# Expert tiles of two half-full experts: 64-slot groups, expert weights stationary, results turned once

**Profiler page.** How to read it: one execution, slowest core, us unless ns; L and a number is a source line. 1 busy time by engine, 2 the same in 40 slices (tenths; PEclk the granted TensorE clock), 3 DMA queues, 4 the chain that set the end, 5 groups by cost and what they waited for, 6 DMA issues and landing times.

```text
span 987.3 us, 33896 instructions
## 1 busy us (share of the span) xinstructions
PE 888.0 (90%) x13160; PEld 638.1 (65%) x13160; DVE 799.0 (81%) x2394; ACT 687.8 (70%) x1187; POOL 737.7 (75%) x690
## 2 busy tenths in 40 slices
PE   5889999999999869899977999999999976799994
PEld 3566777767676656567753666767777765477673
DVE  6789898888889887877755889898888888776773
ACT  6688888888877537667754777867777753566662
POOL 6779989889887836676664989878877874467772
PEclk9999999999999989999997999999999998799997
DMA  5201011010030001122111000000000000112232
GB/s 155 70 19 44 3 45 46 2 45 3 2 104 7 2 13 34 57 48 92 39 45 38 3 3 2 14 3 3 13 3 2 14 2 11 39 45 52 93 70 83
DMA packets 21118, 33.79 MB, mean 34 GB/s; under 512 B 4578, under 2 KB 10466, under 8 KB 20964
## 3 DMA queue, kind: packets, MB, share of 16 engines
q1 hardware_dynamic: 14544, 19.29, 6.3%
q0 software_dynamic: 5888, 12.07, 4.8%
q10 hardware_dynamic: 532, 0.27, 0.1%
HBM read 22.44 MB, written 9.18 MB: 32 GB/s over the span
## 4 chain that ended last, share of the span: by engine, by line
PE 64%; DVE 20%; ACT 5%; issue 5%; POOL 3%; DMA 1%; SPq 0%; POOLq 0%; DVEq 0%; ACTq 0%
PE ps L1582 9%; PE ps L1771 8%; PE ps L1584 8%; PE ps L1583 8%; DVE arena L1244 5%; PE ps L2006 4%; PE ps L1801 4%; PE ps L1737 3%; PE ps L1802 3%; PE ps L1803 3%; PE ps L1811 2%; PE ps L2019 2%; PE ps L2018 2%; PE ps L1748 2%; PE ps L2020 2%
## 5 line engine op out<-in xcount | busy, mean ns | idle before, releaser
L735 POOL TENSOR_TENSOR arena<-arena 128x1024 f16<-128x1024 f32 x190 | 345.1, 1816 | 97.7 <-ACT arena L928 86.9
L920 ACT ACTIVATE arena<-ps,lift 128x1024 f32<-128x1024 f32 (+1 forms) x192 | 186.7, 973 | 87.2 <-PE ps L1781 82.9
L1244 DVE CUSTOM_DVE_ANT_0 arena<-ps,mask_qk 128x512 bf16<-128x512 f32 (+3 forms) x512 | 224.4, 485 | 23.8 <-PE ps L1737 22.7
L1771 PE MATMUL ps<-arena 64*128 64x512 f16 (+3 forms) x1536 | 149.3, 300 | 9.4 <-ACT arena L920 6.1
L782 POOL DMA_INDIRECT arena<-x_rows,arena x92 | 90.0, 978 | 68.9 <-PE ps L1981 37.1
L1801 PE MATMUL ps<-arena 128*128 128x65 f16 x1280 | 132.3, 197 | 0.7 <-DVE arena L1268 0.7
L1802 PE MATMUL ps<-arena 128*128 128x64 f16 x1280 | 131.7, 194 | 0.0
L1803 PE MATMUL ps<-arena 128*128 128x65 f16 x1280 | 131.4, 194 | 0.0
L1801 PEld LDWEIGHTS ps<-arena 128*128 128x128 f16 x1280 | 118.1, 98 | 9.0 <-DVE arena L1268 0.9
L790 POOL DMA_INDIRECT y_rows<-arena x92 | 91.7, 997 | 40.4 <-issue 24.0
L1802 PEld LDWEIGHTS ps<-arena 128*128 128x128 f16 x1280 | 118.6, 99 | 0.2 <-issue 0.2
(11 more groups left out here) (269 smaller groups left out, 2745.4 us busy)
## 6 DMA issues: line engine op xcount, KB each, us to landing
stage<-in_L_ffn_W SPq DMA_DIRECT2D x4, 1024.0 KB, 5.3
arena<-y_rows SPq DMA_DIRECT2D x16, 256.0 KB, 3.5
x_rows<-XN SPq DMA_DIRECT2D x8, 256.0 KB, 2.1
arena<-x_rows,arena POOLq DMA_INDIRECT x92, 2.6
y_rows<-arena POOLq DMA_INDIRECT x92, 2.3
stage<-in_L_attn_Wkv SPq DMA_DIRECT2D x2, 512.0 KB, 6.6
out_x<-X SPq DMA_DIRECT2D x4, 256.0 KB, 2.5
X<-in_L_attn_tokens SPq DMA_DIRECT2D x3, 256.0 KB, 5.2
```

What stands on the lines that cost most here:

```text
L735: g.tensor_tensor(PL[:, b, :, cols], P32[:, :, cols], PH[:, b, :, cols], ALU.subtract).then_inc(s_pl, 1)
L920: a_.activation(P32[:, :, UNIT_AT[u]:UNIT_AT[u] + UNIT_W[u]], ps[:, 4:6, 0:UNIT_W[u]], ACT.Exp, bias=lift[:]).then_inc(s_ex_p, 1)
L1244: v_.tensor_tensor_reduce(masked[:, x, 0:w], ps[:, 2 + x, at:at + w], mask_qk[:, CH - w:CH], 1.0, NEG, ALU.add, ALU.max, accum_out=MX[:, i ...
L1771: mm(ps[:, 4 + x, at:at + w], keys, queries, start=(n_ == 0 and part == 0), stop=False)
```

**Starting point.**

| | before |
|---|---|
| time, median of 3 runs | 988.96 us |
| profiled execution: its time / span in the profile | 989.09 us / 987.3 us |
| mean granted TensorE clock | 0.972 |
| busy share: TensorE / its weight load / VectorE / ScalarE / GpSimd | 90% / 65% / 81% / 70% / 75% |
| TensorE matmul instructions | 13160 |
| TensorE share of the chain that ended last | 64% |
| issue share of that chain | 5% |

**Computes.**

```python
def _L1_ffn_ref(X, Wg, bg, W1, W2, W3):
    B, T, D = (1, 128, 128)
    E, S, H = (8, 2, 512)
    logits = jnp.einsum('btd,de->bte', X, Wg) + bg
    topv, topi = jax.lax.top_k(logits, S)
    w = jax.nn.softmax(topv, axis=-1)
    xs = X[:, :, None, :] * w[..., None]
    out = X
    for e in range(E):
        h = jax.nn.silu(jnp.einsum('btsd,dh->btsh', xs, W1[e])) * jnp.einsum('btsd,dh->btsh', xs, W3[e])
        y = jnp.einsum('btsh,hd->btsd', h, W2[e])
        mask = (topi == e)[..., None]
        out = out + jnp.where(mask, y, 0.0).sum(axis=2)
    return out
...
x = x + 0.5 * _L1_ffn_ref(_layernorm(x, axis=-1), ...)
```

**Patch.** Experts now begin at multiples of 64 slots. A tile still has 128 slots, but its two halves of 64 may belong to two experts, and each half has its own offset. That makes 20 tiles a half, 80 in all. Offsets are loaded for four tiles (eight registers) at a time. In the up and down products the expert weights become the stationary operand, in blocks of 128 x 128, and 64 token columns move; up thereby leaves the hidden units on partitions, so the four transposes of the gated product go, and the result comes out turned and is transposed back once, after a copy on VectorE. The routing weight is applied to the gathered rows on ScalarE. Two more stages are in the pipeline (lags 0 to 5), and the interleaved work is tied to the new tile count.

```diff
     HNT = NT // PARTS
     HCH = NCH // PARTS
-    HT = (TOPK * TOK // PARTS + EXPERTS * (P - 1)) // P
+    SUB = P // 2
+    SUBS = (TOPK * TOK // PARTS + EXPERTS * (SUB - 1)) // SUB
+    HT = (SUBS + 1) // 2
     ETILES = PARTS * HT
...
-        TLAGS = (0, 1, 2, 3)
+        TLAGS = (0, 1, 2, 3, 4, 5)
...
-                        pool.wait_ge(s_t_ps, ETILES * m + t - XRING + 1)
+                        pool.wait_ge(s_xs, ETILES * m + t - XRING + 1)
...
+                def scaled(t, w):
+                    if t % HT == 0:
+                        act.wait_ge(s_r_weight, PARTS * m + t // HT + 1)
+                    act.wait_ge(s_xg_in[t % XRING], moved(m, t % XRING, t + 1))
+                    if t >= 2:
+                        act.wait_ge(s_t_ps, w - 1)
+                    a_.activation(XS[:, t % 2, :], XG[:, t % XRING, :], ACT.Copy, scale=wup[:, t:t + 1]).then_inc(s_xs, 1)
+
                 def token_high(t, w):
                     act.wait_ge(s_t_ps, w + 1)
                     if t >= 2:
@@ -1062,27 +1076,25 @@
                     a_.activation(XTt[:, t % 2, 0], ps[:, 0, 0:P], ACT.Copy).then_inc(s_t_hi, 1)
 
                 def gate(t, w):
-                    if t % HT == 0:
-                        act.wait_ge(s_r_weight, PARTS * m + t // HT + 1)
                     act.wait_ge(s_a_ps, w + 1)
                     if t >= 2:
                         act.wait_ge(s_g32_rdy, w - 1)
-                    a_.activation(SA[:, t % 2, :], ps[:, 1, :], ACT.Silu, scale=wup[:, t:t + 1]).then_inc(s_a_sb, 1)
+                    a_.activation(SA[:, t % 2, :], ps[:, 1, :], ACT.Silu, scale=1.0 / W_UP).then_inc(s_a_sb, 1)
 
                 def product_high(t, w):
-                    act.wait_ge(s_gt_ps, w + 1)
+                    act.wait_ge(s_g32_rdy, w + 1)
                     if t >= GRING:
                         act.wait_ge(s_y_ps, w - GRING + 1)
-                    a_.activation(GH[:, t % GRING].rearrange("p a b -> p (a b)"), ps[:, 3 + t % 2, :], ACT.Copy
+                    a_.activation(GH[:, t % GRING].rearrange("p a b -> p (a b)"), G32[:, t % 2, :], ACT.Copy
                                   ).then_inc(s_g_hi, 1)
 
                 def result(t, w):
                     k = t % YRING
-                    act.wait_ge(s_y_ps, w + 1)
+                    act.wait_ge(s_yb_ps, w + 1)
                     if t >= YRING:
                         act.wait_ge(s_y_out[k], moved(m, k, t))
-                    a_.activation(YS[:, k, :], ps[:, 5, 0:D], ACT.Copy, scale=0.5 / W_UP).then_inc(s_y_sb, 1)
-                run_tiles(m, (token_high, gate, product_high, result), carried)
+                    a_.activation(YS[:, k, :], ps[:, 3, 0:D], ACT.Copy, scale=0.5 / W_UP).then_inc(s_y_sb, 1)
+                run_tiles(m, (scaled, token_high, gate, product_high, None, result), carried)
...
-                step(v_.tensor_scalar(cnt_i[:, 1, :], cnt_i[:, 0, :], int(math.log2(P)), None, ALU.logical_shift_right))
+                step(v_.tensor_scalar(cnt_i[:, 1, :], cnt_i[:, 0, :], int(math.log2(SUB)), None, ALU.logical_shift_right))
...
-                step(v_.tensor_scalar(cnt[:, 3, :], cnt[:, 3, :], float(P), None, ALU.mult))
+                step(v_.tensor_scalar(cnt[:, 3, :], cnt[:, 3, :], float(SUB), None, ALU.mult))
...
+                n_ = 2 * HT
+                at = slice(n_ * h, n_ * (h + 1))
+                step(v_.tensor_tensor(tile_e8, tile_no[:].unsqueeze(2).broadcast_to([P, n_, EXPERTS]),
+                                      cnt[:, 2, :].unsqueeze(1).broadcast_to([P, n_, EXPERTS]), ALU.is_ge))
+                step(v_.tensor_reduce(tile_e[:, 0, 0:n_], tile_e8, AX.X, ALU.add))
+                step(v_.tensor_scalar(tile_e[:, 1, 0:n_], tile_e[:, 0, 0:n_], float(EXPERTS - 1), float(H),
                                       ALU.min, ALU.mult))
-                v_.tensor_copy(tile_ei[:, at], tile_e[:, 1, 0:HT]).then_inc(s_r_tile, 1)
+                v_.tensor_copy(tile_ei[:, at], tile_e[:, 1, 0:n_]).then_inc(s_r_tile, 1)
...
                 def product(t, w):
-                    if t % HT == 0:
-                        dve.wait_ge(s_r_weight, PARTS * m + t // HT + 1)
                     dve.wait_ge(s_a_sb, w + 1)
                     dve.wait_ge(s_b_ps, w + 1)
                     if t >= 2:
-                        dve.wait_ge(s_gt_ps, w - 1)
-                    v_.scalar_tensor_tensor(G32[:, t % 2, :], ps[:, 2, :], wup[:, t:t + 1], SA[:, t % 2, :], ALU.mult,
+                        dve.wait_ge(s_g_lo, w - 1)
+                    v_.scalar_tensor_tensor(G32[:, t % 2, :], ps[:, 2, :], 1.0 / W_UP, SA[:, t % 2, :], ALU.mult,
                                             ALU.mult).then_inc(s_g32_rdy, 1)
 
                 def product_low(t, w):
                     g = t % GRING
                     dve.wait_ge(s_g_hi, w + 1)
-                    v_.tensor_tensor(GL[:, g].rearrange("p a b -> p (a b)"), ps[:, 3 + t % 2, :],
+                    v_.tensor_tensor(GL[:, g].rearrange("p a b -> p (a b)"), G32[:, t % 2, :],
                                      GH[:, g].rearrange("p a b -> p (a b)"), ALU.subtract).then_inc(s_g_lo, 1)
-                run_tiles(m, (token_low, product, product_low, None), carried)
+
+                def result_rows(t, w):
+                    dve.wait_ge(s_y_ps, w + 1)
+                    if t >= 2:
+                        dve.wait_ge(s_yb_ps, w - 1)
+                    v_.tensor_copy(YT[:, t % 2, :], ps[:, 5, 0:P]).then_inc(s_yt_sb, 1)
+                run_tiles(m, (None, token_low, product, product_low, result_rows, None), carried)
...
                 def load_offsets(t):
 
                     _, at = nc.values_load_multi_w_load_instructions(
-                        tile_ei[0:1, t:min(t + 8, HT * (t // HT + 1))], engines=(mybir.EngineType.PE,), min_val=0,
+                        tile_ei[0:1, 2 * t:2 * min(t + 4, HT * (t // HT + 1))], engines=(mybir.EngineType.PE,), min_val=0,
                         max_val=(EXPERTS - 1) * H,
                         skip_runtime_bounds_check_because="VectorE clamps the expert to the last one before it scales")
                     offsets.extend(at)
                 load_offsets(0)
 
                 def turned_token(t, w):
-                    pe.wait_ge(s_xg_in[t % XRING], moved(m, t % XRING, t + 1))
+                    pe.wait_ge(s_xs, w + 1)
                     if t >= 1:
                         pe.wait_ge(s_t_lo, w)
-                    nc.tensor.transpose(ps[:, 0, 0:P], XG[:, t % XRING, :], ident[:]).then_inc(s_t_ps, 1)
+                    nc.tensor.transpose(ps[:, 0, 0:P], XS[:, t % 2, :], ident[:]).then_inc(s_t_ps, 1)
 
                 def up(t, w):
-                    k, e = t % 2, offsets[t]
+                    k = t % 2
                     pe.wait_ge(s_t_lo, w + 1)
                     if t >= 1:
                         pe.wait_ge(s_a_sb, w)
-                    split_mm(ps[:, 1, :], XTt[:, k, 0], XTt[:, k, 1], E1h[:].rearrange("p e h -> p (e h)")[:, ds(e, H)],
-                             E1l[:].rearrange("p e h -> p (e h)")[:, ds(e, H)], s_a_ps)
-                    if t >= 1:
-                        pe.wait_ge(s_g32_rdy, w)
-                    split_mm(ps[:, 2, :], XTt[:, k, 0], XTt[:, k, 1], E3h[:].rearrange("p e h -> p (e h)")[:, ds(e, H)],
-                             E3l[:].rearrange("p e h -> p (e h)")[:, ds(e, H)], s_b_ps)
-                    if t % HT % 8 == 5 and t % HT + 3 < HT:
+                    for bank, wh, wl, inc in ((1, E1h, E1l, s_a_ps), (2, E3h, E3l, s_b_ps)):
+                        if bank == 2 and t >= 1:
+                            pe.wait_ge(s_g32_rdy, w)
+                        for x in range(2):
+                            e = offsets[2 * t + x]
+                            rows = slice(x * SUB, (x + 1) * SUB)
+                            for f in range(HB):
+                                at = ds(e + f * P, P)
+                                ins_ = split_mm(ps[:, bank, f * P + x * SUB:f * P + (x + 1) * SUB],
+                                                wh[:].rearrange("p e h -> p (e h)")[:, at],
+                                                wl[:].rearrange("p e h -> p (e h)")[:, at],
+                                                XTt[:, k, 0, rows], XTt[:, k, 1, rows])
+                        ins_.then_inc(inc, 1)
+                    if t % HT % 4 == 1 and t % HT + 3 < HT:
                         load_offsets(t + 3)
                     if t == HT - 1:
                         pe.wait_ge(s_r_tile, PARTS * m + 2)
                         load_offsets(HT)
 
-                def turned_product(t, w):
-                    k = t % 2
-                    pe.wait_ge(s_g32_rdy, w + 1)
-                    if t >= 2:
-                        pe.wait_ge(s_g_lo, w - 1)
-                    for f in range(HB):
-                        ins_ = nc.tensor.transpose(ps[:, 3 + k, f * P:(f + 1) * P], G32[:, k, f * P:(f + 1) * P], ident[:])
-                    ins_.then_inc(s_gt_ps, 1)
-
```

(80 more changed lines are left out.)

**After the run.** Run time went up by 26.3%.

The changed kernel takes 1249.25 us, median of 8 runs (1247.16 to 1251.3), against 989.3 us before (988.47 to 991.12, 8 runs). The ratio is 1.2626, with a 95% interval of 1.2612 to 1.264: 260 us slower. The profiled execution has a span of 1244.9 us.

What follows compares the result with a forecast made beforehand. TensorE was taken to bound the expert stages: forty tiles of 5.9 us make 236 us in place of 124, about +224 us for both stages; with some 20 us of waits hidden, about +200 us, so 1190 us, range 1070 to 1270 us.

Steps and rivals of the forecast that it cites:

- The issue rate: TensorE, expert stages: three matmuls with register addresses take 0.23 us once nothing hides issue, read after an offset load.
- the tile: New expert-stage tile: 5.9 us, from twenty-four threes at 5.5 us, two transposes and a quarter of an offset load.
- two transposes: TensorE, each new expert tile: two transposes take 0.2 us.
- a quarter of an offset load: Each new expert tile: its share of one offset load every 4 tiles, 0.2 us.
- forty tiles: Each expert stage after the change: forty tiles take 236 us in place of 124 us.
- the base: Old time of each expert stage, taken as 124 us from the second stage's window of 46 tiles.
- The credit of 20 us for waits in the stage heads: Heads of the two expert stages: some 20 us of waits on routing get hidden under the slower tiles.
- The other side: Expert stages: register addresses cost nothing extra, tile about 2.6 us, 12 tiles saved, about 960 us; faster given 0.15.

**Why the prediction was right, and what it mis-sized.**

The forecast was a slowdown to 1190 us, with 1070 to 1270 us as the range; the measured time is 1249.25 us.

**The main cause.** The kernel became slower because it makes 48 weight addresses a tile in place of 12, with instructions that stand in TensorE's own queue between its matmuls, and its matmuls of 64 columns are too short to hide them. With all addresses fixed in the program, and the offset loads gone with them, the changed kernel took 963.94 us in place of 1249.25: 285 us. The same edit in the kernel before gave 8.7 us (980.63 in place of 989.3). So the 260 us split: without address work the new layout is 16.7 us faster than the old one (963.94 against 980.63), and the address work costs it 285.3 us where it cost the old one 8.7. Divided over 3840 calculations, the 285 us are at most 0.074 us each; the trace shows two of them lengthening three matmuls from 0.09 to 0.23 us, 0.07 us each. The 20 offset loads are the smaller part of it: with the loads kept and half of the addresses fixed the kernel took 1038.67 us (one run), so the loads and the other half of the addresses together cost 75 us there. By the trace nearly every load keeps the queue for 0.65 us, some 13 us for all twenty (an estimate; no run removed the loads alone).

**The issue rate, taken from one place of the kernel before, held.** One product in high and low parts is three matmuls with two new addresses, here a three. After an offset load, two threes of the old down product had taken 0.46 us, and I read 0.23 us a three from that as what they cost when nothing hides them. The changed kernel runs most of its threes at 0.22 to 0.24 us. It was no luck that one place gave the rate: the trace of the kernel before has the address instructions there (910.06, 910.18, 910.30) 0.11 to 0.12 us apart, and that of the changed kernel at a median of 0.113 us. The hint was a few irregular rows right behind a gap: where an engine has lost its lead, its next instructions show what issue costs, and everywhere else they show the array.

The Trainium skill, page "TensorE: Matmul & The Clock Gate", section "Wait — 56ns, not 53.3ns?", states that the sequencer keeps its own clock whatever the array does. This case's runs agree: a three takes 0.23 us at a granted clock of 0.93, of 0.50, and of 1.00 with a further matmul added after every three. The same section gives a floor of about 25 ns from start to start for small matmuls; fixed addresses here give 0.03 us.

**The size was 59 us short, and errors on both sides of the sum made it so.** First, the tile: forecast 5.9 us (24 threes 5.5, two transposes 0.2, a quarter of an offset load 0.2), measured 6.36 us on average in the second stage (39 distances from 965.98 to 1213.89). Over 80 tiles that is 37 us. The trace's records of TensorE's queue say where this goes. In one tile of 6.33 us (1123.21 to 1129.54) the 48 address instructions with their matmuls take 5.86 us and not 5.5, and four wait instructions take 0.46 us where the forecast had 0.2 for two transposes. Three of the waits stand at the transposes, and 0.36 us pass from the first of them to the next address instruction (1129.18 to 1129.54); the fourth, before the down product, takes 0.11 us. The forecast had priced the array's work there and left out that a wait, too, is an instruction of that queue. The halved clock is not the reason: with a matmul added after every three and the clock at 1.00, the three waits take the same 0.36 us (1126.12 to 1126.48). The excess in the 5.86 us is mostly six pauses of 0.03 to 0.17 us between address instructions, about 1 us apart, whose cause stays open.

Second, the end of each stage: from the last token transpose to the end of the last scatter it took about 10 us before (965.7 to 976.0) and takes 21 us now (1213.89 to 1234.60), since two more pipeline steps and slow products drain. The forecast's forty tiles leave one tile, 5.9 us, for it, so some 30 us are missing in the two stages.

Third, the base: the forecast took 124 us for each old stage, from a window that began at 850 us, after the head of the second stage (its first tiles, from 838 us). From the first token transpose to the end of the last scatter the old stages took 147 and 138 us, 37 us more together. The credit of 20 us for waits in the stage heads works the same way, and it was 17 us too small. This error made the forecast larger and hid part of the first two: the new stages, forecast at 236 us each, took 270 and 269 us, 66 us more together. So the mechanism was right, and that the total came within 59 us was in part luck. (66 less 17 are 49 us; 7 us of the slowdown lie outside the two stages, and 3 us are the forecast's rounding.)

**The other side did not come.** I had named 960 us as the time if register addresses cost nothing at this pitch. With the addresses fixed the kernel takes 963.94 us, so the number was right for a kernel that this one is not. Its reason was half right: I put the tile at 2.6 us, held by TensorE and ScalarE, and what holds it there over the longest stretches of the chain of waits is GpSimd, with 0.97 us for a gather, 0.99 us for a scatter and 0.30 us of issue before each, 2.57 us. TensorE alone would go at 2.35 us.

**The clock.** The granted clock fell to 0.50, the lower of its two levels (1.2 GHz), in the expert stages, and I had not forecast that. It looks like a cause and is not one: with a fixed-address matmul added after every three, the clock was 1.00 in the middle of the stage and the time 1252.01 us (one run). What preceded the fall was an array that waited inside every three.

**What to carry to other kernels.**

Count the instructions in an engine's queue and not only the busy ones: an address that is computed at run time is an instruction per new address, here about 0.07 us, and it is free only while longer work stands ahead of it in the queue. A wait is an instruction there too, here of 0.11 to 0.13 us. Splitting few long matmuls into many short ones with run-time weights multiplies those instructions and takes away what hid them, so price the new pitch by the rows right behind a gap of the old kernel. A second matmul on the same run-time address costs no more than one on a fixed address (0.02 to 0.03 us behind the first); and a TensorE that reads 92% busy at a halved clock may be waiting for its own queue.

**What the runs showed that was not expected.**

Addresses are made ahead of the array: after fixed-address work, seven products of three matmuls with run-time addresses go at the fixed pitch of 0.09 us before the pace drops to 0.23 us, and with the addresses of one half of each tile fixed, the kernel lost only 75 us of the 285 (1038.67 against 963.94 us, one run). The address instructions themselves keep one pace, 0.11 to 0.12 us from one to the next, in the lead and after it.

A granted clock of 0.51 through 200 us of a stage (1010 to 1210 us) cost nothing that was measured, because the array was not what the stage waited for: 1248 extra matmuls of 256 columns fitted in with no measurable time, and raised the clock to 1.00.
